# Graph attention and multi-head attention fused: the attention weights are turned by VectorE and moved by DMA instead of transposed by TensorE, and the two aggregation halves stand together

### Which function is being tuned?

```python
# first layer, one head, per graph
feat_proj = feats @ fc_w.T + fc_b
q, k = feat_proj @ q_w.T + q_b, feat_proj @ k_w.T + k_b
masked = leaky(q + k.T + (1.0 - adj) * NEG_INF)          # slope 0.01
x = softmax(masked, -1) @ feat_proj + feats
# second layer, 8 heads of 32 features
q, k, v = heads(x @ Wq.T + bq), heads(x @ Wk.T + bk), heads(x @ Wv.T + bv)
logits = q @ k.T / sqrt(32) + log(clip(adj, 1e-8))
out = softmax(logits, -1) @ v
out = layer_norm(x + out @ Wo.T + bo) * gamma + beta
```

### What does the change do?

From group 4 on, VectorE transposes each 32x32 block of `atten` in place within its own block of partitions (`turn_atten`), and 16 DMAs, each of 32 partitions with 512 bytes in each, put the blocks where they belong in `attenT` (`move_blocks`). `attenT` has another order of its axes: the block row stands ahead of the graph. TensorE no longer transposes `atten` in the iterations and ScalarE no longer copies it. `aggregate(t-2, 0)` at the end of an iteration becomes `aggregate(t-3, 0)` ahead of `aggregate(t-3, 1)` in the next; `make_x1T(., 0)` moves likewise on VectorE. `values(t-4, 1)` now stands before `scores(t-4, 1)`. Group 4's `k` is broadcast by TensorE, as those of the groups before it were, and no longer by way of DRAM. Two counts of warm-up matmuls change. `enter` and `leave` follow on every engine.

```diff
@@ -30,25 +30,26 @@
 
 
 BANK_USES = [
-    [("Q1", 4), ("fp0", 1), ("fp1", 1), ("fp3", 1), ("AG0", 2), ("K1", 3)],
-    [("Q0", 4), ("AG1", 3), ("V0", 4), ("fp2", 1), ("ET", 2), ("V1", 4), ("K0", 3)],
+    [("Q1", 4), ("AG0", 3), ("fp0", 1), ("fp1", 1), ("fp3", 1), ("K1", 3)],
+    [("Q0", 4), ("AG1", 3), ("V0", 4), ("fp2", 1), ("V1", 4), ("K0", 3)],
 ]
 LEADING_USES = [
     [("fp0", 0), ("fp1", 0), ("fp3", 0), ("fp0", 1), ("fp1", 1), ("fp3", 1), ("AG0", 0), ("K1", 0), ("Q1", 0),
      ("fp0", 2), ("fp3", 2), ("AG0", 1), ("fp3", 3), ("fp1", 2), ("kb", 2), ("Q1", 1), ("K1", 1), ("fp1", 3),
-     ("fp0", 3), ("kb", 3), ("AG0", 2), ("fp0", 4), ("fp1", 4), ("fp3", 4), ("K1", 2), ("AG0", 3)],
+     ("fp0", 3), ("kb", 3), ("AG0", 2), ("fp0", 4), ("fp1", 4), ("fp3", 4), ("K1", 2), ("AG0", 3), ("kb", 4)],
     [("fp2", 0), ("fp2", 1), ("ET", 0), ("AG1", 0), ("V1", 0), ("K0", 0), ("Q0", 0), ("V0", 0), ("ET", 1),
      ("AG1", 1), ("fp2", 2), ("fp2", 3), ("Q0", 1), ("K0", 1), ("V1", 1), ("ET", 2), ("AG1", 2), ("V0", 1),
      ("fp2", 4), ("ET", 3), ("K0", 2)],
 ]
 FIRST_GRAPH = {3: 3}
 TRAILING_USES = [
-    [("Q1", T - 2), ("K1", T - 1), ("Q1", T - 1)],
+    [("Q1", T - 2), ("AG0", T - 1), ("K1", T - 1), ("Q1", T - 1)],
     [("Q0", T - 2), ("AG1", T - 1), ("V0", T - 2), ("V1", T - 2), ("K0", T - 1), ("Q0", T - 1), ("V0", T - 1), ("V1", T - 1)],
 ]
 WHERE = {name: (b, place, lag) for b, uses in enumerate(BANK_USES) for place, (name, lag) in enumerate(uses)}
-WHERE["kb"] = (0, None, None)
-SPREAD_FROM = 4
+WHERE["kb"], WHERE["ET"] = (0, None, None), (1, None, None)
+SPREAD_FROM = 5
+MOVE_FROM = 4
 
 
 @dataclass(frozen=True)
@@ -112,12 +113,13 @@
         xT_parts = [halves_of("xT0", C, G, N), halves_of("xT1", C, G, N)]
         adj_in, adjT_in = sb("adj_in", G, N), sb("adjT_in", G, N)
         k_turned, k_rows = sb("k_turned", DK), sb("k_rows", G, N)
+        turned = sb("turned", R, G, DK)
         mask, adj_clip = sb("mask", G, N), sb("adj_clip", G, N)
         fp = [sb("fp0", G, D + 2), sb("fp1", G, D + 2)]
         q_eff = sb("q_eff", G)
         logit, leaky = sb("logit", G, N), sb("leaky", G, N)
         neg_max0, neg_leaky_max = sb("neg_max0", G), sb("neg_leaky_max", G)
-        exp0, atten, attenT = sb("exp0", G, N), sb("atten", G, N), sb("attenT", G, N)
+        exp0, atten, attenT = sb("exp0", G, N), sb("atten", G, N), sb("attenT", R, G, DK)
         sum0, rinv0 = sb("sum0", G), sb("rinv0", G)
         x1T = [sb("x1T0", C, G, N), sb("x1T1", C, G, N)]
         x1T_parts = [halves_of("x1T0", C, G, N), halves_of("x1T1", C, G, N)]
...
@@ -284,6 +287,15 @@
                 sp.wait_ge(drained["kb"], u.n)
                 sp.dma_start(k_rows[:, :, :], k_kept_rows.partition_broadcast(P)).then_inc(k_spread, 16)
 
+            def move_blocks(u):
+
+                sp.wait_ge(turned_ready, u.n - MOVE_FROM + 1)
+                sp.wait_ge(filled["AG1"], u.n)
+                for i in range(R):
+                    for j in range(R):
+                        a, b = slice(i * DK, (i + 1) * DK), slice(j * DK, (j + 1) * DK)
+                        sp.dma_start(attenT[b, i, :, :], turned[a, j, :, :]).then_inc(attenT_moved, 16)
+
             def store(k, p):
                 if is_last(k) and p == PAIRS - 1:
                     for s in range(S):
@@ -303,8 +315,6 @@
                 load_xT(Group(5))
                 load_adjT(Group(2))
                 load_adj(Group(5))
-                keep_k(Group(4))
-                spread_k(Group(4))
                 store(Group(0), 0)
 
             def leave():
@@ -326,9 +336,11 @@
                     store(Group(t - 6), 1)
                 if lives(t - 3, 1):
                     load_adjT(Group(t - 3))
-                if lives(t - 1, 2):
+                if lives(t - 1, SPREAD_FROM):
                     keep_k(Group(t - 1))
                     spread_k(Group(t - 1))
+                if lives(t - 2, MOVE_FROM):
+                    move_blocks(Group(t - 2))
                 if lives(t - 5):
                     store(Group(t - 5), 0)
 
@@ -412,12 +424,15 @@
             def aggregate(u, c):
 
                 bank = fill(f"AG{c}", u)
-                pe.wait_ge(drained["ET"], u.n + 1)
+                if u.n < MOVE_FROM:
+                    pe.wait_ge(drained["ET"], u.n + 1)
+                else:
+                    pe.wait_ge(attenT_moved, 16 * R * R * (u.n - MOVE_FROM + 1))
                 for g in range(G):
                     for r in range(R):
                         f0 = c * P + r * DK
                         last = mm(bank[r * DK:(r + 1) * DK, g * N:(g + 1) * N], fp[u.parity][:, g, f0:f0 + DK],
-                                  attenT[:, g, :], start=True, stop=True)
+                                  attenT[:, :, g, :], start=True, stop=True)
                 has_filled(last, f"AG{c}")
 
             def project(k, name, w, o):
@@ -588,6 +603,7 @@
                 transpose_atten(Group(3))
                 aggregate(Group(3), 0)
                 project(Group(2), "K", wk, 0)
+                broadcast_k(Group(4))
 
             def leave():
                 project_out(Group(T - 4), 1)
@@ -596,6 +612,7 @@
                 project(Group(T - 2), "Q", wq, 1)
                 shifted_scores(Group(T - 3), 1)
                 attend(Group(T - 3), 0)
+                aggregate(Group(T - 1), 0)
                 aggregate(Group(T - 1), 1)
                 scores(Group(T - 2), 0)
                 values(Group(T - 2), 0)
@@ -641,6 +658,8 @@
                 if lives(t - 5):
                     shifted_scores(Group(t - 5), 1)
                     attend(Group(t - 5), 0)
+                if lives(t - 3, 4):
+                    aggregate(Group(t - 3), 0)
                 if lives(t - 3, 1):
                     aggregate(Group(t - 3), 1)
                 if lives(t - 4):
@@ -659,17 +678,13 @@
                     transpose_shifts(Group(t - 4), 0)
                 if lives(t - 1, 2):
                     project_x(Group(t - 1), 3)
-                if lives(t - 2, 1):
-                    transpose_atten(Group(t - 2))
                 if lives(t - 4):
                     shifted_scores(Group(t - 4), 0)
                 if lives(t - 5):
                     attend(Group(t - 5), 1)
-                if lives(t - 2, 1):
-                    aggregate(Group(t - 2), 0)
-                if lives(t - 4):
+                if lives(t - 4):
+                    values(Group(t - 4), 1)
                     scores(Group(t - 4), 1)
-                    values(Group(t - 4), 1)
                 if lives(t - 3):
                     project(Group(t - 3), "K", wk, 1)
                     project(Group(t - 3), "K", wk, 0)
@@ -684,14 +699,14 @@
                 last.then_inc(fold_filled, 1)
 
             pe.wait_ge(select_step, 1)
-            warm_up(10)
+            warm_up(16)
             pe.wait_ge(folded_loaded, 16 * len(FOLDED))
             for c in range(C):
                 for o in range(C):
                     last = mm(o_ps[:, 2 * c:2 * c + 2], fcw_nat[:, o, c * P:(c + 1) * P], qk_w[:, o, :],
                        start=(o == 0), stop=(o == C - 1))
             last.then_inc(fold_filled, 1)
-            warm_up(14)
+            warm_up(5)
             pe.wait_ge(fcw_split, 2)
             for g in range(G):
                 project_x(Group(0), g)
@@ -754,7 +769,8 @@
 
             def copy_attenT(u):
                 bank = bank_of("ET", u)
-                has_drained(fn(attenT[:, :, :], bank[:, :], ACT.Copy), "ET")
+                has_drained(fn(attenT[:, :, :, :].rearrange("p i g a -> p g i a"),
+                               bank[:, :].rearrange("p (g i a) -> p g i a", g=G, i=R), ACT.Copy), "ET")
 
             def upper_x1T(u):
                 act.wait_ge(drained["AG0"], u.n + 1)
...
@@ -973,8 +988,6 @@
                     inverse_deviation(Group(t - 5), 0)
                 if lives(t - 1, 2):
                     copy_fp(Group(t - 1), 3)
-                if lives(t - 2, 1):
-                    copy_attenT(Group(t - 2))
                 if lives(t - 4):
                     exp_scores(Group(t - 4), 0, 0)
                     exp_scores(Group(t - 4), 0, 1)
@@ -1098,6 +1111,13 @@
             def invert_sum0(u):
                 dve.wait_ge(exp0_ready, G * (u.n + 1))
                 v.reciprocal(rinv0[:, :], sum0[:, :]).then_inc(rinv0_ready, 1)
+
+            def turn_atten(u):
+
+                dve.wait_ge(atten_ready, u.n + 1)
+                at_least(dve, attenT_moved, 16 * R * R * (u.n - MOVE_FROM))
+                v.transpose(turned[:, :, :, :].rearrange("p j g a -> p g j a"),
+                            atten[:, :, :].rearrange("p g (j b) -> p g j b", j=R)).then_inc(turned_ready, 1)
 
             def make_x1T(u, c):
 
...
@@ -1309,6 +1329,8 @@
                     leaky_relu(Group(t - 2))
                 if lives(t - 1, 2):
                     make_mask(Group(t - 1))
+                if lives(t - 3, 4):
+                    make_x1T(Group(t - 3), 0)
```

(11 more changed lines are left out.)

### Where does the old version spend its time?

The page is one execution under the profiler, slowest core; times in us unless marked ns, Lnnn a source line. Parts: engine busy times, 40 slices in busy tenths (PEclk is TensorE's granted clock), DMA queues, the critical chain, the costliest instruction groups (busy, mean ns, idle before and its releaser), DMA issues.

```text
span 902.8 us, 33430 instructions
## 1 busy us (share of the span) xinstructions
PE 874.9 (97%) x14138; PEld 784.6 (87%) x14138; DVE 677.0 (75%) x1313; ACT 641.1 (71%) x1433; POOL 690.7 (77%) x546
## 2 busy tenths in 40 slices
PE   8897999999999999999999999999999999999985
PEld 7786899899998989999998999998899999887875
DVE  4566688778778878777877877777787778776666
ACT  4565777777877777777777777877778787765543
POOL 2365778888877887887788788788888878877764
PEclk9999999999999999999999999999999999999999
DMA  5102221222222222222222222222122222111011
GB/s 199 50 24 83 68 74 62 78 59 81 84 62 71 72 66 67 84 84 62 63 80 63 71 84 83 62 61 84 61 72 84 72 72 61 49 49 36 26 37 36
DMA packets 38341, 61.73 MB, mean 68 GB/s; under 512 B 4272, under 2 KB 22192, under 8 KB 38192
## 3 DMA queue, kind: packets, MB, share of 16 engines
q1 hardware_dynamic: 38192, 59.59, 21.5%
HBM read 42.74 MB, written 16.83 MB: 66 GB/s over the span
## 4 chain that ended last, share of the span: by engine, by line
PE 90%; DVE 4%; DMA 2%; ACT 1%; issue 1%; POOL 1%; SPq 0%; DVEq 0%; ACTq 0%
PE f_ps L362 39%; PE a_ps L538 9%; PE s_ps L460 7%; PE a_ps L506 7%; PE s_ps L479 6%; PE f_ps L419 6%; PE o_ps L514 6%; PE s_ps L473 3%; PE a_ps L531 3%; PE f_ps L409 1%; DVE neg_max L1114 1%; DMA rows<-in_row_vectors 1%; PE s_ps L466 1%; DVE OT_lo L1142 1%; POOL probs L1431 1%
## 5 line engine op out<-in xcount | busy, mean ns | idle before, releaser
L1431 POOL TENSOR_TENSOR probs<-probs,adj_clip 128x512 f32<-128x512 f32 x252 | 337.3, 1356 | 75.9 <-ACT probs L795 75.5
L1114 DVE TENSOR_REDUCE neg_max<-s_ps 128x4 f32<-128x512 f32 x256 | 163.7, 680 | 3.5 <-PE s_ps L460 3.5
L1107 DVE SCALAR_TENSOR_TENSOR x1T<-f_ps,cols,xT_in 128x512 f32<-128x512 f32 x64 | 48.1, 751 | 152.1 <-PE f_ps L419 151.7
L795 ACT ACTIVATE probs<-s_ps 128x512 f32<-128x512 f32 x256 | 132.8, 604 | 30.0 <-PE s_ps L479 27.1
L1443 POOL TENSOR_TENSOR out_gamma<-scaled,rows 128x512 f32<-128x512 f32 x63 | 84.0, 1333 | 25.8 <-DVE scaled L1181 25.8
L1412 POOL TENSOR_TENSOR xT_lo<-xT_in,xT_hi 128x512 fp32r<-128x512 f32 x62 | 82.1, 1344 | 15.5 <-ACT xT_hi L734 15.5
L1142 DVE TENSOR_TENSOR OT_lo<-OT,OT_hi 128x512 fp32r<-128x512 f32 x64 | 86.8, 1356 | 2.0 <-ACT OT_hi L774 2.0
L1423 POOL TENSOR_TENSOR x1T_lo<-x1T,x1T_hi 128x512 fp32r<-128x512 f32 x62 | 78.4, 1284 | 12.6 <-ACT x1T_hi L763 12.6
L1417 POOL TENSOR_TENSOR atten<-exp,rinv 128x512 f32<-128x512 f32 x32 | 33.4, 1042 | 68.5 <-DVE rinv L1100 68.5
L1452 POOL TENSOR_TENSOR out_sb<-out_gamma,rows 128x512 f32<-128x512 f32 x63 | 81.8, 1298 | 0.2
L362 PE MATMUL f_ps<-fcw_hi,xT_hi 128*128 128x258 f32 x256 | 78.3, 306 | 1.3 <-ACT fp L738 1.2
(11 more groups left out here) (136 smaller groups left out, 2543.4 us busy)
## 6 DMA issues: line engine op xcount, KB each, us to landing
xT_in<-in_xT SPq DMA_DIRECT2D x32, 512.0 KB, 3.6
out<-out_sb SPq DMA_DIRECT2D x63, 256.0 KB, 2.2
adj_in<-in_adj SPq DMA_DIRECT2D x32, 256.0 KB, 2.8
adjT_in<-in_adjT SPq DMA_DIRECT2D x32, 256.0 KB, 3.4
k_rows<-k_kept_rows SPq DMA_DIRECT2D x28, 256.0 KB, 3.2
k_kept_rows<-k_turned SPq DMA_DIRECT2D x112, 0.5 KB
w_in<-in_wT SPq DMA_DIRECT2D x1, 1024.0 KB, 8.1
fcw_nat<-in_fc_w SPq DMA_DIRECT2D x1, 256.0 KB, 3.1
```

Source lines behind the costliest of these rows:

```text
L795: fn(probs[p][:, r, :, :, :], s_ps[r][:, :], ACT.Exp).then_inc(exp_ready, 1)
L1114: v.tensor_reduce(neg_max[:, r, :], s_ps[r][:, :].rearrange("p (j n) -> p j n", j=S * C), AX_X, ALU.max, negate=True).then_inc(max_ready, 1)
L1431: g_.tensor_tensor(probs[p][:, r, :, :, :], probs[p][:, r, :, :, :], adj_clip[:, S * p:S * (p + 1), :].unsqueeze(2).to_broadcast([P, S, C, ...
```

### How long did it take before?

| | before |
|---|---|
| median of 3 runs | 907.14 us (905.06 to 907.54) |
| profiled execution, its own time | 904.63 us |
| profiled execution, span | 902.8 us |
| TensorE matmul busy | 874.9 us (97%) |
| VectorE busy | 677.0 us (75%) |
| ScalarE busy | 641.1 us (71%) |
| GpSimd busy | 690.7 us (77%) |
| DMA, hardware queue | 59.59 MB, 21.5% of 16 engines' span |
| chain that ended last | PE 90%, DVE 4%, DMA 2%, ACT 1%, issue 1%, POOL 1% |

### Faster or slower?

| | before | after |
|---|---|---|
| median | 906.19 us (905.06 to 907.54, 4 runs) | 929.58 us (924.68 to 930.88, 4 runs) |
| profiled execution, own time / span | 904.63 / 902.8 us | 924.68 / 922.8 us |
| TensorE matmul busy | 874.9 us (97%) | 876.1 us (95%) |

A forecast was written before the change was run, and what follows sets the result against it. TensorE was taken as nearly back to back, held twice an iteration by VectorE's chain. +1.53 - 0.5 - 0.05, about +1.0 us, less 0.5 for collisions, over 28 iterations made about 13 us more: 920 us, range 898 to 934.

The forecast's parts named there:

- Removing TensorE's transposes gives almost nothing: First half, before the shifted scores: TensorE would be ready at 422.70 but wait for shiftsT; about 0.05 of 0.53 us saved.
- the time of passing on: First half: shiftsT ends at 423.03, shifted scores start at 423.23; this about 0.20 us was assumed in the second half too.
- The moved blocks have some ten microseconds until they are needed: Blocks moved by DMA before the aggregation: some ten microseconds of room, with no cost counted in the sum.
- Moving `aggregate(0)` takes as much from one stretch as it adds to another: TensorE's stretches in an iteration: the moved aggregation shortens one as much as it lengthens another, adding nothing to the sum.
- Moving `values(1)` ahead of `scores(1)` costs 1.53 us and gives back 0.5: Second half: the stretch before grows by 1.53 us; the wait for VectorE's chain shrinks by about 0.4, perhaps 0.5 us.
- 0.5 more from collisions: VectorE's chain: OT_lo takes 1.80 us; another phase against GpSimd should on average shorten it, counted as 0.5 us back.
- The two gains: Second half, per iteration: up to 0.5 us from a shorter wait for VectorE's chain, and 0.5 us from fewer collisions.

### Why the direction was forecast rightly and the largest cost was not seen

The main cause of the 23 us is SyncE's queue. It issues 16 DMAs for a group one after another at about 0.6 us each, 10.1 us in all, and begins 2.9 us after the blocks are turned, because the steps of `k` stand ahead of them. That uses up the room until TensorE aggregates. In 13 of 27 iterations the last block then lands 2.4 to 3.5 us after its issue instead of 1.8, and TensorE waits for it. With the DMAs left out the changed kernel took 906.68 us instead of 929.58. With 5 DMAs by way of DRAM in place of the 16, computing the same, it took 906.72 us. Read back by 16 DMAs instead of four, out of the same DRAM copy, it took 953.22 us, on another chip: 1.0513 of the kernel before there, where the changed kernel has 1.0249.

Against the points of the prediction:

- *Removing TensorE's transposes gives almost nothing, because VectorE's `shiftsT` holds the shifted scores at the same time.* The mechanism holds: 0.05 us an iteration was forecast, 0.15 us was measured. The kernel before without the transposes took 903.19 us against 906.65, 3.5 us for 28 iterations, where the transposes' own 0.53 us would have made 15 us. The prediction took the 0.20 us between `shiftsT` and the shifted scores for the time of passing on, which is 0.05 us wherever TensorE waits.
- *The moved blocks have some ten microseconds until they are needed, so they are off the path.* This step failed. About 14.9 us lie between the end of the transpose on VectorE (431.82) and the aggregation (446.7 at the earliest). The wait in the queue (2.9 us), the time from the first issue to the last (9.4 us) and the median landing (1.8 us) need 14.1 us of it, so that a landing of 3.2 us is already too late. In the profiled execution these waits are 18.0 us. The prediction compared the room with nothing. Its trace shows four small DMAs of `k` on this queue:

```profile
424.84 1.31 SPq L279 DMA_DIRECT2D k_kept_rows<-k_turned  x4
```

For 16 DMAs that makes 5.2 us. With 2.9 us ahead of them and a landing of 1.8 us the sum is 9.9 us, all of the ten that the prediction had counted. As an estimate it would still have been too low, since a move held the queue for nearly twice as long as a DMA of `k`.

- *Moving `aggregate(0)` takes as much from one stretch as it adds to another.* This step failed too. With the moves left out and `scores(1)` still ahead of `values(1)`, TensorE's stretch that the aggregation left (from the shifted scores to `scores(1)`) is 0.41 us shorter, and the one that it entered (from the next shifted scores to the next `scores(0)`) is 0.88 us longer. The first one gives back so little because `scores(1)` then wait for the exponentials, which the aggregation had covered. An iteration takes 26.76 us, against 26.28 in the old order without the transposes.
- *Moving `values(1)` ahead of `scores(1)` costs 1.53 us and gives back 0.5, and 0.5 more from collisions.* The two gains are there, at 0.55 and 0.53 us, but the step has the wrong sign in the kernel as changed: with the moves left out an iteration takes 26.65 us with `values(1)` first and 26.76 us with `scores(1)` first (906.68 and 910.15 us, ratios 1.0002 and 1.0029), as `values(1)` fills the wait for the exponentials. The step alone, with the aggregation kept in its old place, was not run. The prediction's sum for both moves was 0.5 us an iteration or 13 us; against the kernel before, the undisturbed iteration is 0.22 us longer, 6 us in all. The two stretches that grow gained 0.74 and 0.87 us, together 1.61, and the one that shrinks lost 1.26 us: 0.55 from the distance between `shiftsT` and the shifted scores, 0.17 from row maxima that begin sooner after `scores`, and 0.53 from a shorter chain on VectorE, most of it `OT_lo` at 1.36 us for 1.80. The rest is the 0.15 us of the transposes.
- *Nothing was counted for group 4's `k`.* It was worth 5.5 us: this part alone, in the kernel before, took 901.19 us against 906.65. Ahead of the loop ScalarE had waited 6.71 us for that `k` by way of DRAM, and TensorE 3.95 us for ScalarE.

So 920 us came near 929.58 by errors that partly cancel, and that is luck: 18 us or more of waits on the queue were missed, against 7 us too much for the order and 5.5 us of gain not seen. Without the waits the kernel took 906.68 us, the same as before, and the forecast of a slower kernel would have missed. Whether the moves pass unseen when they are issued ahead of the steps of `k`, or from a second queue, was not run.

The collisions are those of VectorE and GpSimd on operations that read two operands from SBUF: `OT_lo` took 0.68 us at 424.52, when GpSimd was just idle, and 1.36 us at 437.65, when it was not. The Trainium skill, in "SBUF — State Buffer", section "SBUF: two separate sides", says the same: the two engines lock a shared pair of ports for a whole instruction, and the other one waits.

The Trainium skill, in "DMA: Bandwidth & Descriptors", section "Issuing engines are not separate DMA queues", calls the sequencer's time to initiate a DMA "usually small relative to the DMA itself". Here the measurement decides otherwise: one move of 16 KB holds the queue for 0.59 us and lands 1.8 us after its issue began, and since landings overlap and issues do not, 16 of them hold the queue for 10.1 us. The Trainium skill, in "Perfetto Trace Analysis", section "What "DMA-bound" means", names the issuing sequencer as one of the bounds, and says that what is profiled there is not data movement; the trace agrees, with 16 issues one behind the other for 10.1 us and the blocks landing after them.

### What carries over to other kernels?

Before moving work from an engine to DMAs, multiply: count of DMAs times the issue time of a DMA that the same queue already shows, plus what stands ahead in the queue, plus one landing, and compare that with the room in the timeline, as for any engine. Take it as a lower bound, and leave room for the longest landing and not for the median one: here the issues were nearly twice as long as those seen before (0.59 us for 0.33), and the late landings (3.2 us for 1.8) made almost all of the wait. Fewer DMAs with the same small pieces held the queue for half as long, even through DRAM (5.4 us for 10.1). Before calling a moved step neutral, look for what its old place was hiding: here the aggregation had covered a wait for the exponentials. Work taken from the busiest engine gives back only what lies between it and the next chain that ends at the same place; read the distance from the end of that chain to the start of what waits for it.

### What did the runs show of the hardware that was not expected?

- The issue of one DMA of 32 pieces of 512 bytes takes SyncE 0.59 us (median; 0.51 to 1.70) from SBUF to SBUF and 0.42 us (0.30 to 1.97) from DRAM to SBUF. One of 128 such pieces out of DRAM takes 0.43 us, and the four of 0.5 KB that carry `k` together 1.3 us. So the time goes with the DMA far more than with its pieces. Each of the 21 moves whose issue took more than 0.8 us overlaps a 16 KB transfer on the queue of instructions, and so do 19 of the 427 shorter ones; that this is the reason was not isolated. The store that follows the 16 moves took 0.59 us to issue in most iterations, and up to 1.67 us, instead of 0.40.
- The landing of the last block took either 1.75 to 1.82 us or 2.4 to 3.5 us. All 13 of the long ones, and none of the others but one in its last 0.03 us, had an instruction transfer of 0.9 to 1.5 us under way.
- From the end of `shiftsT` on VectorE to the start of the matmul that waits for it 0.05 us pass.
